# Tail of a hybrid block by batch item: non-local attention and norms of item 0 ahead of item 1, first projections in halves

**Trace summary.** The page is one execution under the profiler, slowest core; times in us unless marked ns, Lnnn a source line. Parts: engine busy times, 40 slices in busy tenths (PEclk is TensorE's granted clock), DMA queues, the critical chain, the costliest instruction groups (busy, mean ns, idle before and its releaser), DMA issues.

```text
span 204.4 us, 2918 instructions
## 1 busy us (share of the span) xinstructions
PE 161.1 (79%) x882; PEld 98.3 (48%) x889; DVE 145.5 (71%) x721; ACT 80.9 (40%) x173; POOL 59.4 (29%) x104
## 2 busy tenths in 40 slices
PE   7889789999997989772875499201698899999993
PEld 2367559998694745431323145200544676433430
DVE  1653898991679880599999939999877465855551
ACT  4463556100631995628992128102000532522110
POOL 8691100372345800110550443534503002000000
PEclk9988969999999999998599559955556999999999
DMA  6930000000000000000000000000000000000001
GB/s 190 391 165 0 3 0 2 0 3 0 0 5 3 0 3 0 0 2 0 3 2 0 0 2 0 0 2 0 0 3 2 0 0 0 3 0 2 0 0 51
DMA packets 1283, 4.27 MB, mean 21 GB/s; under 512 B 113, under 2 KB 881, under 8 KB 1010
## 3 DMA queue, kind: packets, MB, share of 16 engines
q1 hardware_dynamic: 1120, 3.90, 5.1%
q10 hardware_dynamic: 146, 0.17, 0.3%
HBM read 3.81 MB, written 0.26 MB: 20 GB/s over the span
## 4 chain that ended last, share of the span: by engine, by line
PE 45%; DVE 36%; ACT 6%; POOL 5%; issue 4%; DMA 2%; POOLq 0%; DVEq 0%; ACTq 0%
PE ps L1202 40%; DVE simr L783 6%; DVE conv_sb L787 4%; DVE conv_sb L778 4%; DVE candr L800 3%; PE ps L1301 3%; DVE arena L812 3%; POOL gn_sh L335 2%; ACT arena L1080 2%; DVE xl L479 2%; DVE bst L468 2%; DVE arena L803 2%; DVE arena L797 2%; DMA x_sb<-x 2%; POOL rstd L358 1%
## 5 line engine op out<-in xcount | busy, mean ns | idle before, releaser
L1202 PE MATMUL ps<-idle_work 128*128 128x512 bf16 (+1 forms) x78 | 25.4, 452 | 8.7 <-DVE veps L473 5.7
L1202 PE MATMUL ps<-arena,w_first 128*32 128x256 f32 (+1 forms) x200 | 19.7, 377 | 6.1 <-ACT arena L1080 5.2
L364 POOL TENSOR_TENSOR wprod<-wprod 128x256 f32<-128x256 f32 x20 | 14.1, 727 | 27.5 <-DVE wprod L655 27.5
L358 POOL TENSOR_TENSOR rstd<-veps,neg_half 128x2 f32<-128x2 f32 x10 | 7.1, 710 | 44.2 <-DVE veps L473 44.2
L1202 PEld LDWEIGHTS ps<-idle_work 128*128 128x128 bf16 x85 | 8.9, 116 | 20.8 <-issue 9.8
L1080 ACT ACTIVATE arena<-qrep,kcol 128x256 f32<-128x256 f32 x46 | 18.8, 495 | 0.2
L1202 PE MATMUL ps<-xlT,w_moe 128*128 128x512 f32 x36 | 18.7, 620 | 0.0
L1202 PEld LDWEIGHTS ps<-arena,w_first 128*32 128x32 f32 (+1 forms) x200 | 13.3, 144 | 11.1 <-ACT arena L1080 6.5
L655 DVE TENSOR_TENSOR wprod<-ps,win_w 128x640 f32<-128x640 f32 x20 | 15.5, 816 | 3.3 <-ACT win_w L1011 1.8
L1202 PE MATMUL ps<-w_first,wprod 128*128 128x128 f32 x100 | 12.7, 276 | 0.0
L393 POOL TENSOR_TENSOR arena<-conv_sb 128x64 f32<-128x64 f32 (+5 forms) x28 | 7.2, 295 | 18.6 <-DVE conv_sb L787 18.6
(11 more groups left out here) (251 smaller groups left out, 342.3 us busy)
## 6 DMA issues: line engine op xcount, KB each, us to landing
w_moe<-pack_moe SPq DMA_DIRECT2D x1, 1728.0 KB, 10.5
w_peer<-pack_peer SPq DMA_DIRECT2D x1, 1057.5 KB, 6.8
w_conv<-pack_conv SPq DMA_DIRECT2D x1, 280.0 KB, 3.8
x_sb<-x SPq DMA_DIRECT2D x1, 256.0 KB, 3.5
out<-out_sb SPq DMA_DIRECT2D x1, 256.0 KB, 2.2
w_mid<-pack_mid SPq DMA_DIRECT2D x1, 232.0 KB, 4.8
w_first<-pack_first ACTq DMA_DIRECT2D x1, 167.0 KB, 3.3
rows<-row ACTq DMA_DIRECT2D x1, 2.8 KB
```

The costliest lines, as they stand in the source:

```text
L358: nc.gpsimd.tensor_tensor(rstd[:, tiles], veps[:, tiles], neg_half[:, tiles], ALU.pow).then_inc(s["ln_rstd"], 1)
L364: nc.gpsimd.tensor_tensor(w[:, 0:2], w[:, 0:2], w[:, 2:4], ALU.add).then_inc(s["wsum_ready"], 1)
L1202: return nc.tensor.matmul(out, lhsT, rhs, start=start, stop=stop)
```

**Old kernel.**

| what | before |
|---|---|
| median of three runs | 206.45 us |
| profiled execution, its own time | 206.14 us |
| its span in the profile | 204.4 us |
| granted TensorE clock, mean over the span | 0.883 |
| busy: TensorE, VectorE, ScalarE, GpSimd | 161.1, 145.5, 80.9, 59.4 us |
| the chain that ended last: TensorE, VectorE, ScalarE, GpSimd | 45%, 36%, 6%, 5% |

**Task.**

```python
t = t + _L2_ffn_ref(_ln_t(t), ...)          # product-key experts
t = t + _L3_attn_ref(_ln_t(t), ...)         # non-local attention
t = t + _L3_ffn_ref(_ln_t(t), ...)          # routed experts

def _L3_attn_ref(x, ...):
    mean = jnp.mean(x, axis=(0, 1)); var = jnp.mean((x - mean) ** 2, axis=(0, 1))   # over both items
    feat = jax.nn.relu(gamma * (x - mean) * jax.lax.rsqrt(var + EPS) + beta)
    t, p, gx = feat @ theta_w.T + theta_b, feat @ phi_w.T + phi_b, feat @ g_w.T + g_b
    attn = jax.nn.softmax(jnp.einsum('bqd,bkd->bqk', t, p), axis=-1)                # within an item
    return x + jnp.einsum('bqk,bkd->bqd', attn, gx) @ w_w.T + w_b

def _L3_ffn_ref(x, ...):
    # router softmax, 6 of 16 experts by token, an expert takes at most 384 tokens;
    # every expert and two shared ones: silu(x @ w_gate.T) * (x @ w_up.T) @ w_down.T
```

**Change tried.** The product-key sums of the items go to two PSUM banks, and VectorE adds and norms them item by item; the addition of the normed tokens to the residual moves behind theta and phi. In the attention, TensorE's, ScalarE's and VectorE's programs take the items in turn: values of item 0 come before scores of item 1, both probability copies go to ScalarE, and products of item 0 come before transposes of item 1. A bias product for all four tiles ahead of the norm is split and moved to the values, and the calls of `stay_busy` are fewer. The first two gate and up projections are issued as halves of 256 columns, item 0's around its neighbour's transposes and ahead of the router, item 1's behind the router.

```diff
         SIM_BANKS = ((3, 7), (4, 5), (3, 7), (4, 5))
-        EXPERT_BANK = 7
+        EXPERT_BANKS = (7, 5)
...
-            dve.wait_ge(s["peer_psum"], TILES)
-            link(nc.vector.tensor_tensor(t_b[:], tiles4(bank(EXPERT_BANK)), t_a[:], ALU.add))
-
-            layer_norm(t_b[:], 1e-5)
-            dve.wait_ge(s["ln_tile"], norm_tiles(3, 1) + TPB)
-
-            nc.vector.tensor_tensor(t_b[:], t_b[:], xl[:, :, 0:C], ALU.add)
+            def after_experts(n):
+                some = slice(n * TPB, (n + 1) * TPB)
+                dve.wait_ge(s["peer_psum"], (n + 1) * TPB)
+                link(nc.vector.tensor_tensor(t_b[:, some], bank(EXPERT_BANKS[n])[:, 0:TOK].rearrange("q (t c) -> q t c", c=C),
+                                             t_a[:, some], ALU.add))
+                return norm_stats(t_b[:], 1e-5, HALVES[n])
+
+            tickets = [after_experts(n) for n in range(NB)]
+            for n in range(NB):
+                norm_apply(tickets[n], t_b[:], HALVES[n])
             for n in range(NB):
                 dve.wait_ge(s["ln_T"], norm_tiles(3, n) + TPB)
                 last = nc.vector.bn_stats(bst[:, n, :], bank((4, 3)[n])[:, batchcols(n)])
@@ -881,27 +884,41 @@
                 dve.wait_ge(s["ph_psum"], n + 1)
                 nc.vector.tensor_scalar(phT[:, n * TOK:(n + 1) * TOK], bank((1, 7)[n])[0:CI, 0:TOK],
                                         wt("first", "phi_b")[0:CI, :], None, ALU.add).then_inc(s["phT_ready"], 1)
-            for t in range(TILES):
-                dve.wait_ge(s["s_psum"], t // TPB * TPB + TPB)
-                nc.vector.tensor_reduce(nmax[:, t:t + 1], bank(3 if t < 2 else 5)[:, (t % 2) * TOK:(t % 2 + 1) * TOK],
-                                        AX.X, ALU.max, negate=True).then_inc(s["nmax_ready"], 1)
-            dve.wait_ge(s["gw_psum"], 1)
-            nc.vector.tensor_copy(gw[:], tiles4(bank(2))).then_inc(s["gw_ready"], 1)
-            dve.wait_ge(s["probT_psum"], 2 * TILES)
-            nc.vector.tensor_copy(probT[:, 1], bank(7).rearrange("q (a w) -> q a w", w=TOK)).then_inc(s["probT_ready"], 1)
-            link(nc.vector.reciprocal(rsum[:], rsum[:]))
-            tickets = []
-            for n in range(NB):
+            dve.wait_ge(s["ln_tile"], norm_tiles(3, 1) + TPB)
+            nc.vector.tensor_tensor(t_b[:], t_b[:], xl[:, :, 0:C], ALU.add).then_inc(s["t5_ready"], 1)
+
+            def largest_scores(n):
+                dve.wait_ge(s["s_psum"], n * TPB + TPB)
+                for t in HALVES[n]:
+                    nc.vector.tensor_reduce(nmax[:, t:t + 1], bank((3, 5)[n])[:, (t % 2) * TOK:(t % 2 + 1) * TOK],
+                                            AX.X, ALU.max, negate=True).then_inc(s["nmax_ready"], 1)
+
+            def values_copied(n):
+                some = slice(n * TPB, (n + 1) * TPB)
+                dve.wait_ge(s["gw_psum"], n + 1)
+                nc.vector.tensor_copy(gw[:, some], bank((2, 1)[n])[:, 0:TOK].rearrange("q (t c) -> q t c", c=C)).then_inc(s["gw_ready"], 1)
+
+            def nonlocal_attended(n):
+                some = slice(n * TPB, (n + 1) * TPB)
+                dve.wait_ge(s["prob_ready"], (n + 1) * TPB)
+                link(nc.vector.reciprocal(rsum[:, some], rsum[:, some]))
+                dve.wait_ge(s["t5_ready"], 1)
                 dve.wait_ge(s["nl_psum"], n + 1)
                 for t in HALVES[n]:
                     last = nc.vector.scalar_tensor_tensor(t_a[:, t, :], bank(NL_BANKS[n])[:, tokcols(t)], rsum[:, t:t + 1], t_b[:, t, :],
                                                           ALU.mult, ALU.add)
                     last.then_inc(s["t6_ready"], 1)
                 dve.wait_ge(s["t6_ready"], (n + 1) * TPB)
-                tickets.append(norm_stats(t_a[:], 1e-5, HALVES[n]))
-
-            for n in range(NB):
-                norm_apply(tickets[n], t_a[:], HALVES[n])
+                return norm_stats(t_a[:], 1e-5, HALVES[n])
+
+            largest_scores(0)
+            values_copied(0)
+            largest_scores(1)
+            values_copied(1)
+            first = nonlocal_attended(0)
+            second = nonlocal_attended(1)
+            norm_apply(first, t_a[:], HALVES[0])
+            norm_apply(second, t_a[:], HALVES[1])
...
-            for t in range(TILES):
-                act.wait_ge(s["nmax_ready"], 2 * (t // 2) + 2)
-                nc.scalar.activation(prob[:, t, :], bank(3 if t < 2 else 5)[:, (t % 2) * TOK:(t % 2 + 1) * TOK], ACT.Exp,
+            def score_exp(t):
+                act.wait_ge(s["nmax_ready"], t // TPB * TPB + TPB)
+                nc.scalar.activation(prob[:, t, :], bank((3, 5)[t // TPB])[:, (t % 2) * TOK:(t % 2 + 1) * TOK], ACT.Exp,
                                      bias=nmax[:, t:t + 1], accum_out=rsum[:, t:t + 1]).then_inc(s["prob_ready"], 1)
-            act.wait_ge(s["probT_psum"], TILES)
-            nc.scalar.activation(probT[:, 0], bank(6).rearrange("q (a w) -> q a w", w=TOK), ACT.Copy)\
-                .then_inc(s["probT_first"], 1)
+
+            def prob_copied(n):
+                act.wait_ge(s["probT_psum"], (n + 1) * 2 * TPB)
+                nc.scalar.activation(probT[:, n], bank(6 + n).rearrange("q (a w) -> q a w", w=TOK), ACT.Copy)\
+                    .then_inc(s["probT_ready"], 1)
+
+            score_exp(0)
+            score_exp(1)
+            score_exp(2)
+            prob_copied(0)
+            score_exp(3)
+            prob_copied(1)
...
-            mm(tiles4(bank(2)), ones_row[:], cbrow[:].unsqueeze(1).to_broadcast([1, TILES, C]), True, False)
-            stay_busy(4, 4)
+            stay_busy(4, 3)
             transposed(3, 0, bank(4))
             transposed(3, 1, bank(3)[:, TOK:])
             stay_busy(8, 0)
-            for n in range(NB):
-                some = batchcols(n)
+
+            def theta_phi(n):
                 pe.wait_ge(s["feat_ready"], n + 1)
-                mm(bank((0, 6)[n])[0:CI, 0:TOK], wt("peer", "theta"), feat[:, some]).then_inc(s["th_psum"], 1)
-                mm(bank((1, 7)[n])[0:CI, 0:TOK], wt("peer", "phi"), feat[:, some]).then_inc(s["ph_psum"], 1)
-            for t in range(TILES):
-                n = t // TPB
+                mm(bank((0, 6)[n])[0:CI, 0:TOK], wt("peer", "theta"), feat[:, batchcols(n)]).then_inc(s["th_psum"], 1)
+                mm(bank((1, 7)[n])[0:CI, 0:TOK], wt("peer", "phi"), feat[:, batchcols(n)]).then_inc(s["ph_psum"], 1)
+
+            def nonlocal_scores(n):
                 pe.wait_ge(s["thT_ready"], n + 1)
                 pe.wait_ge(s["phT_ready"], n + 1)
-                mm(bank(3 if t < 2 else 5)[:, (t % 2) * TOK:(t % 2 + 1) * TOK], thT[:, tokcols(t)],
-                   phT[:, n * TOK:(n + 1) * TOK]).then_inc(s["s_psum"], 1)
-            for t in range(TILES):
-                last = mm(bank(2)[:, tokcols(t)], feat[:, tokcols(t)], gcomb[:], False, t == TILES - 1)
-            last.then_inc(s["gw_psum"], 1)
-            for t in range(TILES):
-                pe.wait_ge(s["prob_ready"], t + 1)
-                n, i = t // TPB, t % TPB
-                for a in range(TPB):
-                    nc.tensor.transpose(bank(6 + n)[:, a * TOK + i * P:a * TOK + (i + 1) * P],
-                                        prob[:, t, a * P:(a + 1) * P], ident).then_inc(s["probT_psum"], 1)
-            stay_busy(3, 4)
-            pe.wait_ge(s["gw_ready"], 1)
-            pe.wait_ge(s["probT_first"], 1)
-            for t in range(TILES):
-                n, i = t // TPB, t % TPB
-                if t == TPB:
-                    last.then_inc(s["nl_psum"], 1)
-                    pe.wait_ge(s["probT_ready"], 1)
-                for a in range(TPB):
-                    last = mm(bank(NL_BANKS[n])[:, tokcols(t)], probT[:, n, a, i * P:(i + 1) * P], gw[:, n * TPB + a, :],
-                              a == 0, a == TPB - 1)
-            last.then_inc(s["nl_psum"], 1)
-
+                for t in HALVES[n]:
+                    mm(bank((3, 5)[n])[:, (t % 2) * TOK:(t % 2 + 1) * TOK], thT[:, tokcols(t)],
+                       phT[:, n * TOK:(n + 1) * TOK]).then_inc(s["s_psum"], 1)
+
+            def nonlocal_values(n):
+                out = bank((2, 1)[n])[:, 0:TOK].rearrange("q (t c) -> q t c", c=C)
+                mm(out, ones_row[:], cbrow[:].unsqueeze(1).to_broadcast([1, TPB, C]), True, False)
+                for a, t in enumerate(HALVES[n]):
+                    last = mm(out[:, a], feat[:, tokcols(t)], gcomb[:], False, a == TPB - 1)
+                last.then_inc(s["gw_psum"], 1)
+
+            def prob_transposed(n):
+                for i, t in enumerate(HALVES[n]):
+                    pe.wait_ge(s["prob_ready"], t + 1)
+                    for a in range(TPB):
+                        nc.tensor.transpose(bank(6 + n)[:, a * TOK + i * P:a * TOK + (i + 1) * P],
+                                            prob[:, t, a * P:(a + 1) * P], ident).then_inc(s["probT_psum"], 1)
+
+            def nonlocal_products(n):
+                pe.wait_ge(s["gw_ready"], n + 1)
```

(68 more changed lines are left out.)

**Outcome.** Change in run time: +1.7%.

The change makes the kernel slower: 209.31 us median of six executions (208.81 to 211.88) against 206.22 us (206.04 to 206.80) before. The ratio is 1.0174, with a 95% interval of 1.0132 to 1.0215.

What follows compares the result with a forecast made beforehand. A chain across the engines was taken to set the order, with TensorE nearly full from the router's mask to the end; -0.75 + 1.3 + 1.4 = about +1.9 us gave 208.3 us, range 206.8 to 209.9 us.

Steps and rivals of the forecast that it cites:

- Theta and phi start 0.75 us earlier: Ahead of the attention: features come 1.1 us earlier, but eight TensorE filler products stand in the way, so theta and phi gain 0.75 us.
- Item 1's addition comes 1.3 us later: In the attention: item 0's values and a 256-column product, 1.06 us, precede item 1's scores; item 1's addition comes 1.3 us later.
- Item 0 gains nothing: Behind the attention: item 0 gains nothing, as its norm is applied behind item 1's statistics; no size of its own.
- The router starts 1.4 us later: At the router: half projections ahead delay it about 1.4 us; its mask takes 3.6 us, with only 1.84 us of projections to fill.
- The strongest way to not slower: Item 1's attention overlaps so well that its norm comes 1.5 us earlier, paying for the router: 206.3 us; faster 0.14, within 0.3% 0.07.

**Why the kernel became slower, and where the prediction missed.**

Two causes of about equal weight add up. First, the halves of the projections: two pairs stand ahead of the router, so the mask comes 1.5 us later behind item 1's addition (of its attention to the residual), and TensorE idles 1.77 us before the running counts by expert, which need the mask. With whole projections put back the kernel took 207.93 us instead of 209.31 us, and with the halves as the only change it took 208.23 us against about 206.3 us. Second, attention by item, with the bias product of the values moved into it: at full clock, item 1's addition comes 2.0 us later after phi (9.48 against 7.48 us), while the earlier norms save only 0.84 us. The front of the change alone, that is the earlier norms and the moved bias product, took 206.36 us, no different from before, so what separates it from the 207.93 us with whole projections is the attention by item. In the trace of the change with its wait filled, which ran at full clock, the terms are -0.83 + 2.00 + 1.52 = +2.7 us, close to the 3.1 us between the medians; where the other 0.4 us lie is not shown.

The prediction was 208.3 us (206.8 to 209.9 us): -0.75 us from an earlier start, +1.3 us in the attention and +1.4 us at the router. The direction and the range held; the sum, +1.9 us, was too small, and mostly by its second term.

- *Theta and phi start 0.75 us earlier, not 1.1 us, because the filler products come into their way.* Right: 0.84 us with the front of the change alone, where the features were ready from 157.9 us on (157.43 us and half of 1.02 us) and theta started at 158.44 us, behind the fillers. In the change's own trace, where the clock rose before the fillers were done (0.88 on average from 157 to 158 us, against 0.50 with the front alone), it was 1.23 us.
- *Item 1's addition comes 1.3 us later against the same start.* This is the term that was mis-sized: at full clock it measured 2.0 us. Its reason failed too. The prediction charged 1.06 us to item 0's values, and a product of 256 columns with them, standing ahead of item 1's scores; with the values of both items put behind both scores only 0.2 us came back, since TensorE must pass the values of both before item 0's transposes in either order. What the runs show instead: the bias product, moved from ahead of the norm into this chain, costs 0.67 us in a kernel that has otherwise no attention by item; the turns of transposes, copy and products cost 0.58 us. That leaves 0.55 us (2.00 - 0.67 - 0.58 - 0.20). No run removed it by itself, but the traces place it: with bias and values split by item TensorE needs 2.44 instead of 2.05 us from the bias product to item 0's transposes, and a second reciprocal on VectorE puts item 1's addition 1.72 instead of 1.53 us behind item 0's where the products of both items run together. These shares are differences between single traces. That the forecast came as near as it did with this reason wrong is in part luck.
- *Item 0 gains nothing, since its norm is applied behind item 1's statistics.* Right: item 0's tiles lead item 1's by 0.93 us in both traces.
- *The router starts 1.4 us later against the norms, and the mask then finds TensorE idle.* Right in what the chain pays: from item 1's addition to the counts it takes 1.52 us more, and TensorE waits 1.77 us (1.76 us with the halves alone). The start itself moved by 1.82 us (175.90 behind 173.26 us, where item 1's tiles are normalised, against 171.67 behind 170.85 us), but the router no longer waits for item 1's tiles half way (0.96 instead of 1.26 us).
- *Left out: the clock behind such a wait.* In the profiled execution, 211.77 us, the clock fell to 0.50 behind the wait and counts to output took 26.34 instead of 24.64 us. Eight filler products in the wait kept it at 1.00 and the 24.64 us, but the median stayed at 209.28 us. A second fall, in the attention, cost this trace 1.19 us, and 0.40 us came back as theta and phi started that much sooner than in the trace with the wait filled (8.10 against 8.50 us behind the expert weights): 1.70 + 1.19 - 0.40 = 2.5 us, which is what separates the 211.77 us from the 209.28 us. So the two falls account for the profiled execution, and perhaps for the other one of 211.88 us, but not for the median; no trace of the change at its median time was taken.
- *The strongest way to not slower, a norm of item 1 that comes 1.5 us earlier.* It did not happen: at full clock item 1's addition, which its norm follows, came 1.2 us later (-0.83 + 2.00 us).

**What to carry to other kernels.**

Work that is moved ahead of the head of a chain is free only where it fits into a gap of the engine that runs it; here the gap between the items was 0.93 us, and two pairs of halves of about 1 us each took the place of work that had covered the mask. Going item by item gave not even item 0 a head start here: TensorE's one program still has the scores and values of both items ahead of item 0's transposes, and with whole projections item 0's addition came 7.14 us after phi instead of 5.96 us. And a product that is moved off one chain is to be priced on the chain that it lands in: the bias product gave back 0.67 of the 0.84 us that the front had gained.

**What the runs showed of the hardware.**

A wait of TensorE of 1.77 us, with 0.23 us busy in the 2 us around it in the kernel with the halves alone, was followed about 1 us after its end by a granted clock of 0.50 for some 3 us; filled with products in the changed kernel, the same stretch stayed at 1.00. Whether the fall comes in every execution is not shown: with the halves alone the times go from 207.34 to 209.33 us, and the trace is of one of 209.25 us. The Trainium skill, Perfetto Trace Analysis, section Matmul Optimizations, says that the matmul engine scales its power with its use and wants matmuls back to back. The traces with the wait open and filled agree.

The other fall agrees less: from 163 to 166 us of the changed kernel TensorE shows 3.00 us busy of 3.00 us, and the clock is 0.68 on average. The same order in the kernel with the filled wait ran at 1.00 there. What set it off in one execution and not in the other stays open; it cost 1.19 us (10.67 against 9.48 us from the end of phi to item 1's addition).
